# Cross-attention and a folded feed-forward on eight cores: weights in 512 KB loads, another warm-up, and new instruction orders

## What was changed

Loads of wq, wk, wv, wo and w2 come two chunks at a time, 512 KB, and both chunks of such a pair wait for one semaphore. w0, w1, x, ctx and the biases are loaded as before. `LOADS` begins with w1.0 and w0.0; wk.2, which was the first load, comes after w2.0. The warm-up is 12 products of a 128 x 128 tile of ones (a memset on VectorE into a part of `probs`) in place of 16 transposes of the identity, and TensorE waits for the ones and no longer for the identity before it. Three more such products (`HOLD`) stand between WH.0.0 and W.0.0. The orders of all four engines are laid out anew; the heads of those of TensorE, ScalarE and VectorE, and what else differs, are shown.

```diff
-WARM_UP = 16
+WARM_UP = 12

 LOADS = """
-wk.2 w1.0 w0.0 w1.1 w0.1 w1.2 x0 w0.2 w1.3 wk.0 w0.3 ctx wk.3 wk.1 w2.0 w2.3 w2.2 w2.1 wq.1 wq.2 wv.0 x1 bk wv.1
-wq.3 wo.3 wo.0 wq.0 wv.3 bq wv.2 x2 bf x3 bo wo.2 bv wo.1
+w1.0 w0.0 w1.1 w0.1 w1.2 x0 w0.2 ctx w1.3 w0.3 wk.0 w2.0 wk.2 w2.2 x1 wq.0 wq.2 bq wv.0 bk bo wv.2 wo.2 x2 bv wo.0
+bf x3
 """
     "tensor": """
-        WH.0.0 W.0.0 WH.0.1 W.0.1 WH.0.2 W.0.2 WH.0.3 W.0.3 XT.0.0 XT.0.1 K.0.0 K.0.1 K.0.2 K.0.3 W.1.0 W.1.1 W.1.2
-        W.1.3 KT.0.0 Q.0.0 Q.0.1 Q.0.2 XT.1.0 Q.0.3 S.0.0 XT.1.1 V.0.0 Q.1.0 Q.1.1 Q.1.2 S.0.1 Q.1.3 T.0.0 T.0.1
+        WH.0.0 HOLD.0.0 HOLD.0.1 HOLD.0.2 W.0.0 WH.0.1 W.0.1 WH.0.2 W.0.2 WH.0.3 W.0.3 K.0.0 XT.0.0 XT.0.1 K.0.1
+        K.0.2 K.0.3 W.1.0 W.1.1 W.1.2 W.1.3 KT.0.0 Q.0.0 Q.0.1 Q.0.2 Q.0.3 XT.1.0 XT.1.1 S.0.0 Q.1.0 Q.1.1 Q.1.2
+        Q.1.3 XT.2.0 XT.2.1 S.0.1 T.0.0 V.0.0 Q.2.0 Q.2.1 T.0.1 T.0.2 S.1.0 T.0.3 T.0.4 T.0.5 T.0.6 T.0.7 Q.2.2
...
     "scalar": """
-        hi.wk.2 hi.w1.0 hi.w0.0 hi.w1.1 hi.w0.2 hi.w1.3 hi.wk.0 hi.wk.3 hi.ctx.0 fhi.0.0 fhi.0.1 fhi.0.2 hi.w2.3
+        hi.w0.0 hi.w0.1 hi.w1.1 hi.w0.2 hi.ctx.0 hi.w1.3 hi.w0.3 hi.wk.0 hi.wk.1 hi.w2.0 hi.wk.2 fhi.0.0 fhi.0.1
...
     "vector": """
-        lo.w1.1 hi.w0.1 lo.w0.1 hi.w1.2 xstat.0.0 lo.w0.2 lo.w1.3 hi.w0.3 xnorm.0.1 lo.w0.3 lo.wk.0 xnorm.0.0
+        hi.w1.0 hi.w1.2 lo.w0.1 lo.w1.2 xstat.0.0 lo.w0.2 lo.ctx.0 xnorm.0.1 xnorm.0.0 lo.w0.3 lo.wk.0 hi.w2.1
...
         WHOLE = ("wq", "wv", "wo", "w2")
+        IN_PAIRS = ("wk",) + WHOLE
...
         probs = sb("probs", [P, UNITS, SLOTS, KEYS])
+        ones = probs[:, 0, 0]
...
         in_w = {w: [sem(f"in_{w}{k}") for k in range(C)] for w in WEIGHTS}
+        for w in IN_PAIRS:
+            in_w[w] = [in_w[w][k - k % 2] for k in range(C)]
...
                     w, k = name.split(".")
+                    if w in IN_PAIRS:
+                        pair = slice(int(k), int(k) + 2)
+                        sp.dma_start(raw[w][:, pair], weight_in[w][pair].rearrange("c p d -> p c d")
+                                     ).then_inc(in_w[w][int(k)], 16)
+                        continue
...
         def _(dve):
+            nc.vector.memset(ones, 1.0).then_inc(ones_ready, 1)
...
         def _(pe):
-            pe.wait_ge(ident_ready, 2)
+            def hold(*_):
+
+                return nc.tensor.matmul(ps[:, KT_BANK, 0:P], ones, ones, start=True, stop=True)
+
+            pe.wait_ge(ones_ready, 1)
             for _ in range(WARM_UP):
-                nc.tensor.transpose(ps[:, KT_BANK, 0:P], ident[:], ident[:])
+                hold()
...
             def transpose_keys(*_):
+                pe.wait_ge(ident_ready, 2)
...
             def transpose_xn(t, s):
+                if (t, s) == (0, 0):
+                    pe.wait_ge(ident_ready, 2)
```

More of the change, by code:

```diff
@@ L65 @@
     "tensor": """
-        WH.0.0 W.0.0 WH.0.1 W.0.1 WH.0.2 W.0.2 WH.0.3 W.0.3 XT.0.0 XT.0.1 K.0.0 K.0.1 K.0.2 K.0.3 W.1.0 W.1.1 W.1.2
-        W.1.3 KT.0.0 Q.0.0 Q.0.1 Q.0.2 XT.1.0 Q.0.3 S.0.0 XT.1.1 V.0.0 Q.1.0 Q.1.1 Q.1.2 S.0.1 Q.1.3 T.0.0 T.0.1
-        T.0.2 T.0.3 XT.2.0 XT.2.1 T.0.4 T.0.5 S.1.0 Q.2.0 Q.2.1 T.0.6 T.0.7 X.0.0 Q.2.2 Q.2.3 X.0.1 S.1.1 O.0.0
-        T.1.0 T.1.1 O.0.1 Z.0.0 S.2.0 T.1.2 T.1.3 T.1.4 T.1.5 F.0.0 T.1.6 T.1.7 XT.3.0 X.1.0 XT.3.1 X.1.1 S.2.1
-        Q.3.0 Q.3.1 O.1.0 O.1.1 T.2.0 T.2.1 T.2.2 S.3.0 Z.0.1 Z.1.0 Q.3.2 Q.3.3 F.0.1 T.2.3 T.2.4 T.2.5 T.2.6 F.1.0
@@ L71 @@
-        T.2.7 T.3.0 X.2.0 X.2.1 S.3.1 Z.1.1 O.2.0 O.2.1 T.3.1 T.3.2 T.3.3 T.3.4 F.1.1 T.3.5 T.3.6 T.3.7 X.3.0 X.3.1
-        Z.2.0 O.3.0 O.3.1 F.2.0 Z.2.1 Z.3.0 Z.3.1 F.2.1 F.3.0 F.3.1 F.3.2
+        WH.0.0 HOLD.0.0 HOLD.0.1 HOLD.0.2 W.0.0 WH.0.1 W.0.1 WH.0.2 W.0.2 WH.0.3 W.0.3 K.0.0 XT.0.0 XT.0.1 K.0.1
+        K.0.2 K.0.3 W.1.0 W.1.1 W.1.2 W.1.3 KT.0.0 Q.0.0 Q.0.1 Q.0.2 Q.0.3 XT.1.0 XT.1.1 S.0.0 Q.1.0 Q.1.1 Q.1.2
+        Q.1.3 XT.2.0 XT.2.1 S.0.1 T.0.0 V.0.0 Q.2.0 Q.2.1 T.0.1 T.0.2 S.1.0 T.0.3 T.0.4 T.0.5 T.0.6 T.0.7 Q.2.2
@@ L73 @@
+        Q.2.3 X.0.0 X.0.1 S.1.1 T.1.0 O.0.0 T.1.1 O.0.1 T.1.2 T.1.3 Z.0.0 T.1.4 S.2.0 T.1.5 T.1.6 XT.3.0 XT.3.1
+        F.0.0 T.1.7 Q.3.0 Q.3.1 Q.3.2 X.1.0 X.1.1 S.2.1 T.2.0 T.2.1 O.1.0 O.1.1 T.2.2 S.3.0 Z.0.1 Z.1.0 T.2.3 Q.3.3
+        F.0.1 F.1.0 T.2.4 T.2.5 T.2.6 T.2.7 T.3.0 X.2.0 X.2.1 S.3.1 T.3.1 T.3.2 Z.1.1 O.2.0 O.2.1 T.3.3 F.1.1 T.3.4
+        T.3.5 T.3.6 T.3.7 X.3.0 X.3.1 Z.2.0 O.3.0 O.3.1 Z.2.1 F.2.0 Z.3.0 Z.3.1 F.2.1 F.3.0 F.3.1 F.3.2
 """,
     "scalar": """
-        hi.wk.2 hi.w1.0 hi.w0.0 hi.w1.1 hi.w0.2 hi.w1.3 hi.wk.0 hi.wk.3 hi.ctx.0 fhi.0.0 fhi.0.1 fhi.0.2 hi.w2.3
@@ L76 @@
[L76 to L80, removed]
@@ L81 @@
-        chi.1.1 tanh.0.0 exp.2.4 exp.2.5 qhi.3.0 qhi.3.1 exp.2.6 exp.2.7 copy.2.2 copy.2.0 copy.2.1 exp.3.0 zhi.0.1
-        zhi.1.0 qhi.3.2 qhi.3.3 copy.2.3 tanh.0.1 exp.3.1 copy.2.5 exp.3.2 exp.3.3 copy.3.0 chi.2.0 chi.2.1 tanh.1.0
-        zhi.1.1 exp.3.4 exp.3.5 exp.3.6 exp.3.7 copy.3.1 copy.3.5 copy.3.7 tanh.1.1 chi.3.0 chi.3.1 zhi.2.0 zhi.2.1
+        hi.w0.0 hi.w0.1 hi.w1.1 hi.w0.2 hi.ctx.0 hi.w1.3 hi.w0.3 hi.wk.0 hi.wk.1 hi.w2.0 hi.wk.2 fhi.0.0 fhi.0.1
+        fhi.0.2 hi.w2.3 hi.w2.2 fhi.0.3 xhi.0.0 xhi.0.1 hi.wq.0 hi.wq.1 hi.wv.0 hi.wv.1 hi.wq.3 fhi.1.0 hi.wq.2
@@ new lines @@
+        fhi.1.1 fhi.1.2 fhi.1.3 hi.wv.2 qhi.0.0 khi.0.0 qhi.0.1 qhi.0.2 qhi.0.3 xhi.1.0 xhi.1.1 hi.wv.3 exp.0.0
+        exp.0.1 qhi.1.0 exp.0.2 qhi.1.1 exp.0.3 qhi.1.2 qhi.1.3 xhi.2.0 xhi.2.1 exp.0.4 exp.0.5 exp.0.6 exp.0.7
+        qhi.2.0 qhi.2.1 copy.0.2 copy.0.3 exp.1.0 exp.1.1 exp.1.2 exp.1.3 qhi.2.2 qhi.2.3 chi.0.0 chi.0.1 exp.1.4
+        exp.1.5 exp.1.6 exp.1.7 zhi.0.0 copy.1.2 copy.1.5 xhi.3.0 xhi.3.1 exp.2.0 exp.2.1 exp.2.2 tanh.0.0 exp.2.3
+        qhi.3.0 qhi.3.1 qhi.3.2 chi.1.0 chi.1.1 exp.2.4 exp.2.5 exp.2.6 exp.2.7 copy.2.1 zhi.0.1 zhi.1.0 qhi.3.3
@@ L84 @@
+        exp.3.0 exp.3.1 exp.3.2 exp.3.3 tanh.0.1 copy.2.5 tanh.1.0 copy.2.6 chi.2.0 chi.2.1 copy.3.2 copy.3.1
+        zhi.1.1 exp.3.4 exp.3.5 exp.3.6 exp.3.7 copy.3.3 copy.3.4 copy.3.7 chi.3.0 chi.3.1 tanh.1.1 zhi.2.0 zhi.2.1
         zhi.3.0 zhi.3.1 tanh.2.0 tanh.2.1 tanh.3.0 tanh.3.1 tanh.3.2
@@ L102 @@
-        ystat.3.0 res.3.1 ystat.3.1 ynorm.3.1 arg.2.0 zlo.2.1 zlo.3.0 zlo.3.1 res2.2.0 arg.2.1 res2.2.1 arg.3.0
-        arg.3.1 res2.3.0 arg.3.2 res2.3.2
+        hi.w1.0 hi.w1.2 lo.w0.1 lo.w1.2 xstat.0.0 lo.w0.2 lo.ctx.0 xnorm.0.1 xnorm.0.0 lo.w0.3 lo.wk.0 hi.w2.1
+        lo.wk.1 lo.w2.1 hi.wk.3 lo.wk.3 flo.0.0 lo.w2.0 lo.w2.3 lo.w2.2 flo.0.1 flo.0.2 flo.0.3 xstat.1.0 xlo.0.0
+        xnorm.1.1 xnorm.1.0 kbias.0.0 lo.wq.3 flo.1.0 xlo.0.1 lo.wq.1 lo.wq.0 flo.1.1 flo.1.2 flo.1.3 xstat.2.0
+        klo.0.0 qlo.0.0 hi.wo.3 hi.wo.2 qlo.0.1 qlo.0.2 lo.wv.1 hi.wo.0 xlo.1.0 xlo.1.1 max.0.0 max.0.1 qlo.0.3
@@ new lines @@
+        lo.wo.3 max.0.2 max.0.3 rec.0.0 xnorm.2.0 lo.wv.2 rec.0.1 qlo.1.0 qlo.1.1 xstat.3.0 qlo.1.2 rec.0.2 qlo.1.3
+        rec.0.3 max.0.4 max.0.5 max.0.6 xlo.2.0 xlo.2.1 copy.0.0 rec.0.4 vals.0.0 max.0.7 rec.0.5 rec.0.6 rec.0.7
+        qlo.2.0 qlo.2.1 copy.0.1 max.1.0 max.1.1 copy.0.4 copy.0.5 copy.0.6 max.1.2 max.1.3 xnorm.3.0 hi.wo.1
+        copy.0.7 rec.1.0 rec.1.1 rec.1.2 rec.1.3 qlo.2.2 qlo.2.3 clo.0.0 clo.0.1 max.1.4 max.1.5 max.1.6 max.1.7
+        copy.1.0 rec.1.4 res.0.0 ystat.0.0 copy.1.1 rec.1.5 ynorm.0.0 rec.1.6 res.0.1 ystat.0.1 copy.1.4 rec.1.7
@@ new lines @@
+        copy.1.3 zlo.0.0 max.2.0 max.2.1 max.2.2 xlo.3.0 xlo.3.1 copy.1.6 arg.0.0 rec.2.0 rec.2.1 ynorm.0.1 copy.1.7
+        max.2.3 qlo.3.0 qlo.3.1 clo.1.0 qlo.3.2 rec.2.2 rec.2.3 res2.0.0 max.2.4 clo.1.1 max.2.5 max.2.6 copy.2.0
+        max.2.7 rec.2.4 res.1.0 ystat.1.0 rec.2.5 rec.2.6 ynorm.1.0 copy.2.2 res.1.1 max.3.0 zlo.0.1 zlo.1.0
+        ystat.1.1 qlo.3.3 max.3.1 max.3.2 max.3.3 rec.2.7 rec.3.0 rec.3.1 copy.2.3 arg.0.1 arg.1.0 copy.2.4 copy.2.7
+        copy.3.0 clo.2.0 rec.3.2 rec.3.3 clo.2.1 ynorm.1.1 max.3.4 zlo.1.1 max.3.5 max.3.6 max.3.7 rec.3.4 res.2.0
@@ L104 @@
+        res2.1.0 rec.3.5 rec.3.6 ystat.2.0 res.2.1 rec.3.7 ystat.2.1 arg.1.1 copy.3.5 copy.3.6 ynorm.2.0 clo.3.0
+        clo.3.1 res2.1.1 zlo.2.0 res.3.0 ystat.3.0 ynorm.2.1 res.3.1 ystat.3.1 zlo.2.1 ynorm.3.1 arg.2.0 arg.2.1
+        zlo.3.0 zlo.3.1 res2.2.1 arg.3.0 arg.3.1 arg.3.2 res2.3.1 res2.3.2
 """,
     "gpsimd": """
-        lo.wk.2 lo.w1.0 lo.w0.0 lo.w1.2 xrstd.0.0 lo.wk.3 lo.wk.1 lo.wq.1 lo.wq.3 xrstd.1.0 xrstd.2.0 lo.wo.3
-        xnorm.2.1 norm.0.0 lo.wo.2 norm.0.1 norm.0.2 norm.0.3 norm.0.4 norm.0.5 lo.wo.1 norm.0.6 norm.0.7 xrstd.3.0
@@ L108 @@
[L108 to L111, removed]
+        lo.w1.0 lo.w0.0 lo.w1.1 xrstd.0.0 lo.w1.3 lo.wk.2 xrstd.1.0 lo.wv.0 lo.wq.2 xrstd.2.0 xnorm.2.1 norm.0.0
@@ new lines @@
+        lo.wo.0 lo.wv.3 bias.0.0 lo.wo.2 norm.0.1 norm.0.2 norm.0.3 norm.0.4 norm.0.5 norm.0.6 norm.0.7 xrstd.3.0
+        bias.0.1 lo.wo.1 norm.1.0 norm.1.1 norm.1.2 norm.1.3 norm.1.4 yrstd.0.0 norm.1.5 norm.1.6 xnorm.3.1 bias.1.0
+        yrstd.0.1 norm.1.7 bias.1.1 bias.2.0 norm.2.0 norm.2.1 norm.2.2 norm.2.3 bias.2.1 bias.3.0 yrstd.1.0
```

(6 more changed lines are left out.)

## What the kernel has to compute

```python
def reference(x, ctx, in_proj_weight, in_proj_bias, out_w, out_b, w0, w1, w2, b_f):
    # x: (4, 2048, 512), ctx: (4, 128, 512), 16 heads of 32
    # first layer
    w_q, w_k, w_v = split(in_proj_weight, 3); b_q, b_k, b_v = split(in_proj_bias, 3)
    q = layernorm(x) @ w_q.T + b_q
    k = ctx @ w_k.T + b_k
    v = ctx @ w_v.T + b_v
    attn = softmax(q k^T * 32 ** -0.5)      # per head
    x = x + (attn v) @ out_w.T + out_b
    # second layer
    h = layernorm(x) @ w0 @ w1 @ w2
    return x + tanh(h + b_f)
```

## Baseline

| what | before |
|---|---|
| time, median of 3 | 157.54 us |
| the profiled execution: its time; span of its slowest core | 158.32 us; 156.5 us |
| spans of the eight cores | 154.2 to 156.5 us |
| PE busy | 145.7 us (93%) |
| DVE, ACT, POOL busy | 113.6, 93.4, 77.6 us |
| read from HBM | 10.75 MB |

### Profiler output for the unedited kernel

How to read it: one execution, slowest core, us unless ns; L and a number is a source line. 1 busy time by engine, 2 the same in 40 slices (tenths; PEclk the granted TensorE clock), 3 DMA queues, 4 the chain that set the end, 5 groups by cost and what they waited for, 6 DMA issues and landing times.

```text
span 156.5 us, 3485 instructions; the slowest of 8 cores (154.2 to 156.5 us)
## 1 busy us (share of the span) xinstructions
PE 145.7 (93%) x1240; PEld 122.8 (78%) x1240; DVE 113.6 (73%) x239; ACT 93.4 (60%) x349; POOL 77.6 (50%) x77
## 2 busy tenths in 40 slices
PE   6399998999999988999999999999998999999980
PEld 6278886889989977987888698898867886788870
DVE  0069749599999889977896697929637975777651
ACT  3404253655569598597969989383895935205121
POOL 1644330350442775956255799724951997143000
PEclk9999999999999999999999999999999999999999
DMA  4999999895000000000000001000010010100114
GB/s 144 221 280 337 325 327 322 265 332 198 2 6 0 4 0 0 4 0 0 6 0 0 2 4 66 7 2 0 4 67 0 4 67 0 67 0 4 67 67 134
DMA packets 6784, 13.06 MB, mean 83 GB/s; under 512 B 880, under 2 KB 1136, under 8 KB 6768
## 3 DMA queue, kind: packets, MB, share of 16 engines
q1 hardware_dynamic: 6768, 12.85, 25.7%
HBM read 10.75 MB, written 2.10 MB: 82 GB/s over the span
## 4 chain that ended last, share of the span: by engine, by line
PE 43%; ACT 6%; POOL 4%; DVE 3%; issue 2%; DMA 2%; DVEq 0%; POOLq 0%
PE ps L576 28%; PE ps L671 5%; PE ps L681 5%; ACT probs L419 4%; PE ps L692 4%; POOL x_sb L316 2%; PE ps L598 2%; DMA out_y<-work 2%; POOL work L328 1%; DVE ctx_o L496 1%; POOL probs L393 1%; DVE zn_t_lo L513 0%; DVE neg_max L487 0%; DVEq L545 0%; ACT ctx_o L427 0%
## 5 line engine op out<-in xcount | busy, mean ns | idle before, releaser
L419 ACT ACTIVATE probs<-ps,neg_max 128x128 f32<-128x128 f32 x128 | 45.3, 410 | 4.6 <-DVE neg_max L487 4.5
L393 POOL TENSOR_TENSOR probs<-probs,rden 128x512 f32<-128x512 f32 x32 | 33.4, 1061 | 22.4 <-DVE rden L492 22.3
L419 ACT ACTIVATION_READ_ACCUMULATOR probs<-ps,neg_max 128x1 f32 x128 | 32.0, 250 | 0.0
L487 DVE TENSOR_REDUCE neg_max<-ps 128x4 f32<-128x512 f32 x32 | 20.5, 679 | 1.0 <-PE ps L671 1.0
L576 PE MATMUL ps<-xn_t,wq_hi 128*128 128x256 f32 x128 | 19.7, 285 | 0.0
L576 PEld LDWEIGHTS ps<-xn_t,wq_hi 128*128 128x128 f32 x128 | 16.8, 188 | 0.7 <-DVE q L507 0.4
L576 PE MATMUL ps<-wo_hi,ctx_o 128*128 128x512 f32 x64 | 17.1, 396 | 0.2 <-ACT ctx_o L427 0.2
L681 PE MATMUL ps<-ident,probs 128*128 128x128 f32 x128 | 16.4, 275 | 0.7 <-DVE q L507 0.7
L681 PEld LDWEIGHTS ps<-ident,probs 128*128 128x128 f32 x128 | 14.3, 141 | 2.6 <-DVE q L507 1.1
L339 ACT COPY probs_t<-ps 128x512 f32<-128x512 f32 x14 | 8.0, 615 | 10.5 <-PE ps L681 10.4
L576 PEld LDWEIGHTS ps<-wo_hi,ctx_o 128*128 128x128 f32 x64 | 11.6, 188 | 2.7 <-issue 0.4
(11 more groups left out here) (108 smaller groups left out, 302.8 us busy)
## 6 DMA issues: line engine op xcount, KB each, us to landing
w_raw<-in_w SPq DMA_DIRECT2D x8, 256.0 KB, 9.2
x_sb<-in_x SPq DMA_DIRECT2D x4, 512.0 KB, 12.2
out_y<-work SPq DMA_DIRECT2D x7, 256.0 KB, 2.6
wk_raw<-in_wk_t SPq DMA_DIRECT2D x4, 256.0 KB, 9.2
w_raw<-in_w_t SPq DMA_DIRECT2D x4, 256.0 KB, 7.2
wq_raw<-in_wq_t SPq DMA_DIRECT2D x4, 256.0 KB, 11.2
wv_raw<-in_wv_t SPq DMA_DIRECT2D x4, 256.0 KB, 12.3
wo_raw<-in_wo_t SPq DMA_DIRECT2D x4, 256.0 KB, 12.9
```

What stands on the lines that cost most here:

```text
L393: nc.gpsimd.tensor_tensor(probs[:, n], probs[:, n], rden[:, n].unsqueeze(2).to_broadcast([P, SLOTS, KEYS]), ALU.mult).then_inc(norm_done, 1)
L419: last = nc.scalar.activation(probs[:, n, i], by_slot(ps[:, SCORE_BANKS[n % HG]])[:, i], ACT.Exp, bias=neg_max[:, n, i:i + 1], accum_out=d ...
L487: nc.vector.tensor_reduce(neg_max[:, n], by_slot(ps[:, SCORE_BANKS[n % HG]]), AX.X, ALU.max, negate=True).then_inc(max_done, 1)
```

## Forecast, written ahead of the run

TensorE was taken to bound the kernel almost everywhere except the head; the head could give 4 to 5 us, arrivals take part back, leaving some 2.7: 157.5 - 2.7 = 154.8 us, range 153.2 to 156.9.

## Measured

New time over old: 0.9858, so faster.

The kernel after takes 155.56 us, the median of 4 runs (155.27 to 156.06), against 157.66 us of before run beside it: a ratio of 0.9858, 95% interval 0.9822 to 0.9894, 2.1 us faster.

The account below looks back on a forecast made before the run.

Parts of the forecast that it names:

- the gain of 2.7 us in the head: Ahead of the key transposes: the head could give 4 to 5 us, arrivals take part back, some 2.7 us reach the end.
- The fold starts earlier and reaches the full pace: First fold: w0.0's cast starts 1.5 to 2.5 us sooner; about twelve half-pace products had cost some 2.5 us too much.
- products of ones are needed for this: Warm-up and first fold: products of ones keep TensorE at work up to and inside the fold, bringing full pace earlier.
- The fold ends near 17.5 us, the second fold begins at 22.5 to 23: Head: first fold ends near 17.5 us instead of 21.2; second fold begins at 22.5 to 23 instead of 25.55.
- the last chunk of w0 0.9 us sooner: Load queue in the head: w0's last chunk is the eleventh 256 KB rather than the twelfth, about 0.9 us sooner.
- VectorE's chain: Adverse case: VectorE, busy 26.03 of 30 us and taking more copies, falls behind in the new order; no separate size.
- From there TensorE's work is the same and nearly gapless: From the second fold on: same TensorE work, nearly no gaps, so some 2.7 us should reach the end.
- a way to lose: Score phases: VectorE late in the new order, waits eat more than the gain, 158.5 us; chance of slower 0.10.
- The 512 KB loads: Loads of wk and w2: pairs release nothing until both halves arrive; in the adverse case, part of 158.5 us.

## Looking back

### Why the time fell by 2.1 us, and where the prediction was right and wrong

**The main cause.** The change is faster because of the new orders behind the fold: with them TensorE goes through the same steps in 1.9 us less. With the kernel before kept up to the transposes of the keys and the new orders of all engines from there on, the ratio to before was 0.9883, beside 0.9858 with the whole change; with the new loads, warm-up and head but the old orders behind, it was 0.9979, interval 0.9949 to 1.0009. TensorE's stretch from the key transposes to its last product holds the same steps in all of them. In the median of the eight cores it took 115.1 us before, 113.2 us after, 113.2 us with the new orders there alone, and 115.3 us with the new head alone.

**Size, direction, range: right, but by luck.** The prediction was 154.8 us, 153.2 to 156.9, and the time is 155.56 us. The argument placed the gain of 2.7 us in the head, the part ahead of the key transposes. The head gave 0.3 us at most likely, and none that is clear of noise. The 1.9 us that make up the time came from a part in which the prediction expected nothing.

**"The fold starts earlier and reaches the full pace": right.** It starts at 5.24 us in place of 7.63 on the slowest cores, and its first four products take 1.18 us in place of 2.07. That products of ones are needed for this was wrong: with the sixteen transposes put back into the new kernel the first four took 1.19 to 1.29 us on five of the eight cores, and the ratio was 0.9836, not to be told from 0.9858. What changed beside the warm-up is the earlier load of w0's first chunk, which closed a wait of 1.7 to 2.4 us between warm-up and fold; that this wait was the cause of the half pace is likely and was not tried by itself.

**"The fold ends near 17.5 us, the second fold begins at 22.5 to 23": wrong, the step that failed.** The fold ended at 19.2 us in the median of the cores (20.4 on the slowest), before at 20.6 (21.2): 1.4 us sooner and not 3.7. The second fold began at 24.6 us (25.93 on the slowest), before at 24.9. The prediction took a full pace from the start to the end of the fold, but the data sets the end. It priced the last chunk of w0 0.9 us sooner, as one chunk less stands ahead of it. Its rounding began at 14.8 us in the median of both kernels; that of the third chunk began at 11.7 us for 12.3, and on the slowest core of after only at 13.54. DMA is full to about 37 us in both, at 265 to 337 GB/s by slices from 8 to 35 us, and the change reads the same 10.75 MB. So TensorE waits inside the fold, for 0.99 and 0.97 us on the slowest core, for 0.4 to 1.2 us in all on the others. From the fold's end to the second fold it is 5.4 us where it was 4.4, which takes the next 1 us. That is VectorE's chain, which the prediction named but did not price: on the slowest core the first pair of w2 lands at 19.60 us, and VectorE then splits wk, w2 and the fold's result until 25.8 us without a gap. TensorE waits 1.32 us for the last piece of w2.

One of these splits shows a further price: VectorE's subtraction at 21.61 us took 1.78 us where the same operation takes 0.68, while GpSimd did its own from 21.55 us, 1.29 us long. The Trainium skill, "SBUF — State Buffer", section "SBUF: two separate sides", says that VectorE, in an instruction with two inputs from SBUF (the on-chip memory), and GpSimd take a shared pair of ports under an exclusive lock, and that the one that comes second is blocked for the whole instruction. By that rule 1.78 us is about the rest of GpSimd's 1.29 and VectorE's 0.6, and the trace agrees.

**"From there TensorE's work is the same and nearly gapless": half right, and it hid the gain.** The work is the same, 1109 matmul records in the stretch of both traces, and the gaps are few: 1.5 us of 115.1 before and 1.2 us of 113.2 after. What did not hold is that the same work takes the same time in another order: outside these gaps it took some 1.6 us less. The prediction looked at the order here only as a way to lose.

**What the new orders do there.** They put the value product, tile 2's first queries and tile 1's first scores between the first and the later transposes of tile 0's probabilities, keep steps of one kind together more often, give two of the copies of tile 0 to ScalarE, and split GpSimd's and VectorE's work anew. What keeping together does can be read in single rows. The transposes of tile 2's two halves take 1.04 us as one run of eight (51.72 us, after), and 0.60 and 0.66 as two runs of four (58.12 and 58.94 us, before). The context products of tile 0 take 1.93 us as one run of 32, and 1.07 each as two runs of 16 (the second is shown). The timeline of PE of before, then of after:

```profile
70.47 1.07 PE L692 MATMUL ps<-probs_t,vals 128*32 128x256 f32 x16
```

```profile
68.93 1.93 PE L710 MATMUL ps<-probs_t,vals 128*32 128x256 f32 x32
```

A product's length in the profile reaches over the start of the next: a transpose counts 0.275 us, and eight of them take 1.04. So a short hold between two steps need not show as idle. How much of the 1.6 us is fewer changes of kind and how much are such holds, and what ends them, is not shown. Nor is it shown that VectorE's load is what held TensorE up. VectorE is as busy in this stretch after (91.14 us on the slowest core) as before (90.18). One step was moved by itself: with the last query product of tile 1 and its rounding ahead of tile 0's second scores, as in the new orders, but all else old, the largest wait went, and waits of 1.00 and 0.68 us for VectorE's copies came. That kernel took about 161 us. It shows that taking away this one wait gives nothing here, and fits a VectorE that was late anyway; but the move also placed VectorE's work in another order. With the new orders between the key transposes and tile 1's second scores alone the stretch was 114.0 us, 1.1 of the 1.9 us. Which of the moves carries them, and where the other 0.8 us is made, was not separated.

**The 512 KB loads: no effect that can be measured**, neither the loss nor a gain. With single loads in the same order the ratio was 0.9847 (0.9767 to 0.9928), with pairs 0.9858.

### What to carry to other kernels

When a change comes with a new order of everything, exchange the halves of the order at a step where both have done the same work, and compare the stretch of the bounding engine on either side of it, on all cores and not on the slowest alone; two such runs said here what the totals could not. A right total is no proof of its terms. An earlier start is worth nothing if the next thing the engine needs is the end of a full DMA queue and of another engine's serial work: price that chain first, not the start. And a single wait taken away in a stretch in which a second engine is nearly full can come back elsewhere and cost more than it did. Idle time is not all that an order can save: here the same products took some 1.6 us less of busy time.

### What the runs showed of the hardware that was not expected

- Waits can lower TensorE's clock in the middle of a kernel. In the kernel with tile 1's last query product moved, TensorE worked 1.90 us of the 3 us from 56 us on, and the granted clock then stood at 0.50 and 0.51 from 62 to 68 us, 1.00 again from 68 us. TensorE was busy throughout those 6 us at half pace, so they cost some 3 us (half of 6 us), more than the 1.7 us of the two waits. It is not a matter of the waits alone: another core of the same execution was busy for only 1.33 of those 3 us and kept 1.00, and its stretch was 2.7 us shorter (115.95 for 118.66). The kernel before, with 20.86 of 22 us busy from 50 to 72 us, shows 1.00.
- Sixteen fp32 transposes are nearly as good a warm-up as products of ones, if the real work follows at once: 1.19 to 1.29 us for the first four products of the fold on five of eight cores, and 1.55 to 2.07 on three, against 1.17 to 1.33 on all eight behind products of ones. Behind a wait of 2.40 us they took 2.07.
- The granted clock reads 1.00 in windows in which the products run at half pace, as in the first fold of the kernel before, where it reads 1.00 from 5 to 15 us and four products take 2.07 us. On another core of the same execution, core 1, the first four products took 1.20 us and the next eight 1.90 and 1.91 for four, and there the window shows the fall (the granted clock is its third figure from the end):

```profile
9.00:12.00 3.00, 3.00 (x9) 2.35 (x8) 1.42 (x4) 0.00 (x0) 1.27 (x1) 0.50 0.97 308
```

The length of a known product is the surer sign at the start of a kernel.
